# Attention and mixture-of-experts layer on eight cores: float32 maxima for the first chunk, placing by slot, exponentials for two heads

### What is the reference?

```python
q, k, v = proj(x, Wq), proj(x, Wk), proj(x, Wv)          # 16 heads of 8
q = q * cos + rotate_half(q) * sin
k = k * cos + rotate_half(k) * sin
attn = softmax(einsum('bhsd,bhtd->bhst', q, k) * 8 ** 0.5)
x = layernorm(x + merge(einsum('bhst,bhtd->bhsd', attn, v)) @ Wo.T)
scores = sigmoid(x @ gate_w.T)
_, sel = top_k(scores + expert_bias, 2)
routed = sum over the 2 selected e of down_e(relu(up_e(score_e * x)) ** 2)   # bfloat16 weights
x = layernorm(x + routed + shared_down(relu(shared_up(x)) ** 2))
```

### What was edited?

- Chunk 0 takes its maxima from float32 scores: the turned queries are masked to one pair (`masked_q`, 8 tiles made on DVE, ACT and POOL) and multiplied with the turned keys `roped` in float32. For this the rows of queries and keys are laid out as (w, dim, pair) instead of (head, dim). The matmuls and copies that placed the first four pairs are gone, and the row maxima of chunk 0 no longer wait for the parts.
- `kq_op` is filled by one transfer per slot for all eight pairs, with strided target partitions: ten for keys and the first 256 queries, six for the other 256 queries.
- A step's two heads have their scores in two banks, their 8 matmuls alternate between the halves, and one exponential of 1024 columns serves both (32 instructions instead of 64).
- All 8 PSUM banks are one pool, and every word of `PE_ORDER` names its banks. Most filler matmuls are gone.
- Some work moves between ACT, DVE and POOL (copies of sums, relus, squares, scaling of expert outputs), and every order is new. In `PE_ORDER` the down projections of chunk 0 (`y0.0`, `y1.0`) stand behind the last `pv`.

```diff
-            def place_first():
...
-                        m = mm(k_banks[i], spread_sb[rows, part, :], parts[rows, slot_k, 0:SEQ], start=False,
-                               stop=(part == 2))
+            def first_scores(n):
+                take("mf", n)
+                pe.wait_ge(*masked[n])
+                pe.wait_ge(k_roped, 1)
+                for w, b in enumerate(BANKS["mf", n]):
+                    rows = slice(HALF * w, HALF * (w + 1))
+                    m = mm(ps[:, b, :], masked_q[rows, n, :], roped[rows, 0:SEQ], start=True, stop=True)
+                m.then_inc(max_filled, 1)
+                hand("mf", n, (max_taken, n + 1))
...
+            def place_both(slot):
+                sp.wait_ge(preset, 2)
+                for x in range(2):
+                    sp.wait_ge(*(part0, part1, part2)[K_PARTS[slot]][x])
+                sp.dma_start(kq_op[slot:P:SLOTS, :, 0:SEQ + FIRST], parts[:, K_PARTS[slot], 0:SEQ + FIRST])\
+                  .then_inc(placed, 16)
...
                 for t in range(CHUNKS):
-                    m = mm(exp_ps[:, w, P * t:P * (t + 1)], kq_op[rows, j, P * t:P * (t + 1)],
-                           kq_op[rows, j, SEQ + P * c:SEQ + P * (c + 1)], start=True, stop=True)
+                    for w, b in enumerate(BANKS["ex", n]):
+                        rows = slice(HALF * w, HALF * (w + 1))
+                        m = mm(ps[:, b, P * t:P * (t + 1)], kq_op[rows, j, P * t:P * (t + 1)],
+                               kq_op[rows, j, SEQ + P * c:SEQ + P * (c + 1)], start=True, stop=True)
                 m.then_inc(exp_filled, 1)
...
-                nc.scalar.activation(probs[:, q % RING, e % 4, :], exp_ps[:, e % 2, :], ACT.Exp, scale=SCALE)\
-                    .then_inc(probs_ready, 1)
+                nc.scalar.activation(probs[:, q % RING, 2 * (n % 2):2 * (n % 2) + 2, :], two_banks("ex", n), ACT.Exp,
+                                     scale=SCALE).then_inc(probs_ready, 1)
```

More of the change, by code:

```diff
@@ L97 @@
[L97 to L100, removed]
-"""
-BANKS = (
[4 rows of a table removed]
-)
-DIRECT = (3,)
-def words(order):
-    return [(w.split(".")[0], int(w.split(".")[1])) for w in order.split()]
+rq.0 mq.1 n1.1 mq.4 c2.1 n1.0 ar.0 c2.0 n1.2 hi.0 lo.0 le.0 ng.0 le.1 le.2 le.3 hi.1 le.4 c2.2 lo.1 hi.2 lo.2
@@ new lines @@
+hi.3 lo.3 hi.4 hi.5 om.0 lo.5 hi.6 lo.6 hi.7 lo.7 e1.0 pw.0 cb.1 hi.8 lo.8 gd.0 hi.9 lo.9 bi.0 s2.0 om.2 pw.1
+e1.1 pa.0 ff.0 bi.1 sf.1 pw.2 e1.2 pa.1 bi.2 om.3 ff.2 e1.3 pw.3 sq.3 h1.3 v2.0 sf.3 p2.0 pa.3 ff.3 v2.1 p2.1
+v2.2 p2.2 v2.3 p2.3
+"""
+Y_COUNT = {(0, 0): 1, (0, 1): 2, (1, 0): 3, (1, 1): 4, (2, 0): 5, (2, 1): 6, (3, 0): 7, (3, 1): 8}
+def words(order):
+    out = []
+    for word in order.split():
+        name, _, banks = word.partition("@")
+        kind, n = name.split(".")
+        out.append((kind, int(n), tuple(int(b) for b in banks.split(",") if b)))
+    return out
@@ L117, in place @@
+BANKS = {(kind, n): banks for kind, n, banks in words(PE_ORDER) if kind != "fl"}
 def place(step):
@@ L154, in build_layer, with each, shared @@
-        BANK |= {f"ex{i}": exp_ps[:, i, :] for i in range(2)}
-        BANK |= {"pv": aux_ps[:, 0, :], "misc": aux_ps[:, 1, :]}
-        pv_ps = BANK["pv"]
+        def each(name, n=CHUNKS):
+            return [sem(f"{name}{c}") for c in range(n)]
+        def shared(name, word):
+            counts = {}
+            for engine, order in (("act", ACT_ORDER), ("dve", DVE_ORDER), ("pool", POOL_ORDER)):
+                numbers = [n for kind, n, _banks in words(order) if kind == word]
+                if numbers:
+                    by = sem(f"{name}_{engine}")
+                    counts |= {n: (by, k + 1) for k, n in enumerate(numbers)}
+            return counts
@@ new lines, in build_layer @@
+        angles_filled, first_angles, more_angles = sem("angles_filled"), sem("first_angles"), each("more_angles", 2)
+        q_filled, k_filled, q_turned, k_turned, k_roped, q_roped = (
+            sem(n) for n in ("q_filled", "k_filled", "q_turned", "k_turned", "k_roped", "q_roped"))
+        masked = shared("masked", "mq")
+        rest_filled, rest_turned, rest_roped = (sem(n) for n in ("rest_filled", "rest_turned", "rest_roped"))
+        part0, part1, part2, remain_done = (
+            shared(n, w) for n, w in (("part0", "c0"), ("part1", "c1"), ("part2", "c2"), ("remain_done", "n1")))
@@ L239, in build_layer @@
+        placed, rest_placed = sem("placed"), sem("rest_placed")
         v_filled, v_taken, woc_filled, woc_taken = (
             sem(n) for n in ("v_filled", "v_taken", "woc_filled", "woc_taken"))
[L241 to L244, removed]
@@ L245, in build_layer @@
-        rest_placed = [sem(f"rest_placed{b}") for b in range(2)]
+        gate_negated = sem("gate_negated")
         max_filled, max_taken = sem("max_filled"), sem("max_taken")
-        neg_hi, neg_lo, neg_filled, neg_taken = (sem(n) for n in ("neg_hi", "neg_lo", "neg_filled", "neg_taken"))
-        neg_placed = [sem("neg_placed0"), sem("neg_placed1")]
+        neg_hi, neg_lo, neg_taken = (shared(n, w) for n, w in (("neg_hi", "hi"), ("neg_lo", "lo"), ("neg_taken", "nr")))
+        neg_placed = each("neg_placed", NEG_RING)
@@ L260, in build_layer @@
-        score2_done, score2r_done = sem("score2_done"), sem("score2r_done")
+        gden_done, biased_done, score2_done, score2r_done, picked_done, factor_done = (
+            shared(n, w) for n, w in (("gden_done", "gd"), ("biased_done", "bi"), ("score2_done", "s2"),
+                                      ("score2r_done", "sf"), ("picked_done", "pa"), ("factor_done", "ff")))
         up_filled = [sem(f"up_filled{k}") for k in range(3)]
-        relu_done = [sem(f"relu_done{k}") for k in range(3)]
@@ L263, in build_layer @@
-        hid_done = [each(f"hid_done{k}_") for k in range(3)]
-        sh_taken, sh_squared, ys_filled, base_done = (
-            sem(n) for n in ("sh_taken", "sh_squared", "ys_filled", "base_done"))
-        y_filled, y_scaled = sem("y_filled"), sem("y_scaled")
+        relu_done = [shared(f"relu_done{k}_", f"r{k}") for k in range(3)]
+        hid_done = [shared(f"hid_done{k}_", f"h{k}") for k in range(3)]
+        sh_taken, sh_squared = shared("sh_taken", "sr"), shared("sh_squared", "sq")
+        ys_filled, base_done, y_filled = sem("ys_filled"), sem("base_done"), sem("y_filled")
@@ L267, in build_layer @@
+        y_scaled = [shared(f"y_scaled{half}_", f"s{half}") for half in range(2)]
         sum_filled, stats_done, aggr_done, eps_done, veps2_done, rstd2_done, out_done, stored = (
@@ L338, in projections @@
-            def projections():
-                pe.wait_ge(xt_loaded, 16)
-                pe.wait_ge(wk_loaded, 16)
-                for j in range(2):
-                    mm(max_ps[:, 2 * j, :], wk_sb[:, j, :], xt[:, :], start=True, stop=True).then_inc(proj_filled, 1)
-                pe.wait_ge(wq_loaded, 16)
-                for j in range(2):
-                    m = mm(max_ps[:, 2 * j + 1, 0:P], wq_sb[:, j, :], xt[:, 0:P], start=True, stop=True)
-                m.then_inc(proj_filled, 1)
@@ L375, in project_rest, with take @@
-            def project_rest(b):
-                first, n = REST[b]
-                take("misc")
-                for j in range(2):
-                    m = mm(BANK["misc"][:, n * j:n * (j + 1)], wq_sb[:, j, :], xt[:, first:first + n], start=True,
-                           stop=True)
-                m.then_inc(rest_filled, 1)
-                hand("misc", rest_turned, b + 1)
+            emptied = {b: () for b in range(8)}
+            def take(kind, n):
+                for b in BANKS[kind, n]:
+                    for by, value in emptied[b]:
+                        pe.wait_ge(by, value)
@@ new lines, in hand, with fill, angles @@
+            def hand(kind, n, *waits):
+                for b in BANKS[kind, n]:
+                    emptied[b] = waits
+            def fill(n, b):
+                for by, value in emptied[b]:
+                    pe.wait_ge(by, value)
+                for _ in range(n):
+                    mm(ps[:, b, :], warm[:, 0:P], warm[:, :], start=True, stop=True)
+            def angles(_):
+                take("an", 0)
+                pe.wait_ge(tab_loaded, 16)
+                for j, b in enumerate(BANKS["an", 0]):
+                    m = mm(ps[:, b, :], tab_sb[:, SEQ + P * j:SEQ + P * (j + 1)], tab_sb[:, 0:SEQ], start=True, stop=True)
+                m.then_inc(angles_filled, 1)
+                hand("an", 0, (first_angles, 1), (more_angles[0], 1), (more_angles[1], 1))
@@ new lines, in project_queries, with project_rest @@
+            def project_queries(_):
+                take("pq", 0)
+                pe.wait_ge(wq_loaded, 16)
+                pe.wait_ge(xt_loaded, 16)
+                for j in range(2):
+                    m = mm(bank("pq", 0)[:, FIRST * j:FIRST * (j + 1)], wq_sb[:, DIM * j:DIM * (j + 1)], xt[:, 0:FIRST],
+                           start=True, stop=True)
+                m.then_inc(q_filled, 1)
```

(131 more changed lines are left out.)

863 lines of the change are left out of this document (418 added, 445 removed), and 4 rows, old and new, of the table BANKS.

### Where does the old version spend its time?

The page is one execution under the profiler, slowest core; times in us unless marked ns, Lnnn a source line. Parts: engine busy times, 40 slices in busy tenths (PEclk is TensorE's granted clock), DMA queues, the critical chain, the costliest instruction groups (busy, mean ns, idle before and its releaser), DMA issues.

```text
span 105.1 us, 2896 instructions; the slowest of 8 cores (102.8 to 105.1 us)
## 1 busy us (share of the span) xinstructions
PE 86.6 (82%) x1146; PEld 56.2 (54%) x1146; DVE 65.0 (62%) x126; ACT 57.5 (55%) x124; POOL 40.6 (39%) x102
## 2 busy tenths in 40 slices
PE   5995359989938999749999989999898899895650
PEld 2351017543316556427676647777576687884440
DVE  5048660498920367999999998881712036698711
ACT  3244370141746457365885896689876975263000
POOL 7790088027140001001174551036652567774120
PEclk9999965599995579999999999999999999999955
DMA  2889914720223560000000000000000000000000
GB/s 50 210 271 158 108 23 51 142 57 0 36 39 58 84 95 2 2 6 5 3 8 3 0 8 0 8 0 1 0 6 6 20 6 0 6 25 0 25 0 25
DMA packets 5144, 4.06 MB, mean 39 GB/s; under 512 B 2148, under 2 KB 4476, under 8 KB 5132
## 3 DMA queue, kind: packets, MB, share of 16 engines
q1 hardware_dynamic: 3516, 2.15, 9.9%
q0 software_dynamic: 1072, 1.48, 9.4%
q10 hardware_dynamic: 544, 0.26, 0.8%
HBM read 2.91 MB, written 0.26 MB: 30 GB/s over the span
## 4 chain that ended last, share of the span: by engine, by line
PE 67%; ACT 13%; DVE 11%; issue 4%; POOL 2%; POOLq 1%; DVEq 0%; ACTq 0%
PE aux_ps L465 16%; PE exp_ps L447 10%; PE max_ps L424 6%; PE aux_ps L404 5%; ACT probs L645 5%; DVE negmax L747 3%; PE max_ps L569 3%; ACT relu_bf L672 2%; ACT kq_op L581 2%; PE max_ps L342 2%; PE aux_ps L379 2%; PE aux_ps L556 2%; PE aux_ps L552 2%; PE aux_ps L518 2%; PE exp_ps L388 2%
## 5 line engine op out<-in xcount | busy, mean ns | idle before, releaser
L747 DVE TENSOR_REDUCE negmax<-max_ps 128x2 f32<-128x1024 f32 x32 | 37.8, 1210 | 11.8 <-PE max_ps L424 11.5
L645 ACT ACTIVATE probs<-exp_ps 128x512 f32<-128x512 f32 x64 | 35.8, 597 | 12.3 <-PE exp_ps L447 11.7
L447 PE MATMUL exp_ps<-kq_op 64*128 64x128 bf16 x256 | 17.7, 226 | 1.9 <-ACT probs L645 0.9
L465 PE MATMUL aux_ps<-probs,v_op 128*32 128x128 f32 x512 | 18.6, 290 | 0.7 <-ACT probs L645 0.6
L447 PEld LDWEIGHTS exp_ps<-kq_op 64*128 64x128 bf16 x256 | 11.1, 97 | 9.2 <-ACT probs L645 3.0
L465 PEld LDWEIGHTS aux_ps<-probs,v_op 128*32 128x32 f32 x512 | 14.0, 116 | 3.0 <-ACT probs L645 1.4
L424 PE MATMUL max_ps<-kq_op 64*128 64x512 bf16 x64 | 13.1, 412 | 2.4 <-DVE negmax L747 1.4
L969 POOL TENSOR_TENSOR hid<-relu_bf 128x512 bf16<-128x512 bf16 x9 | 9.3, 1037 | 5.0 <-ACT relu_bf L672 4.9
L919 POOL CAST negpart<-negmax 128x8 bf16<-128x8 f32 (+2 forms) x9 | 1.7, 190 | 23.5 <-DVE negmax L747 23.5
L404 PE MATMUL aux_ps<-warm 128*128 128x512 bf16 x25 | 8.1, 440 | 1.0 <-ACT kq_op L581 1.0
L424 PEld LDWEIGHTS max_ps<-kq_op 64*128 64x128 bf16 x64 | 3.5, 97 | 6.1 <-issue 3.0
(11 more groups left out here) (177 smaller groups left out, 150.6 us busy)
## 6 DMA issues: line engine op xcount, KB each, us to landing
kq_op<-parts POOLq DMA_DIRECT2D x4, 160.0 KB, 4.9
post_sb<-in_post SPq DMA_DIRECT2D x1, 524.0 KB, 4.7
kq_op<-parts_q SPq DMA_DIRECT2D x8, 64.0 KB, 2.4
xt<-in_x_t SPq DMA_DIRECT2D x1, 256.0 KB, 3.4
upm<-in_up_main POOLq DMA_DIRECT2D x1, 256.0 KB, 5.2
dnm<-in_down_main POOLq DMA_DIRECT2D x1, 256.0 KB, 6.3
kq_op<-parts_q SPq DMA_DIRECT2D x8, 32.0 KB, 2.0
out_y<-y_out SPq DMA_DIRECT2D x4, 64.0 KB, 1.6
```

Of the source, the lines that this page charges most:

```text
L447: m = mm(exp_ps[:, w, P * t:P * (t + 1)], kq_op[rows, j, P * t:P * (t + 1)], kq_op[rows, j, SEQ + P * c:SEQ + P * (c + 1)], start=True, st ...
L465: m = mm(pv_ps[rows:rows + VCOLS, P * a:P * (a + 1)], v_op[:, t, 2 * pair_of(a, i) + w, :], probs[:, q % RING, j, P * t:P * (t + 1)], star ...
L645: nc.scalar.activation(probs[:, q % RING, e % 4, :], exp_ps[:, e % 2, :], ACT.Exp, scale=SCALE)\
L747: nc.vector.tensor_reduce(negmax[:, n, :], max_ps[:, 2 * (n % 2):2 * (n % 2) + 2, :], AX.X, ALU.max, negate=True).then_inc(max_taken, 1)
```

### How long did it take before?

| | us |
|---|---|
| time, median of 3 runs (106.72, 109.86, 110.45) | 109.86 |
| the profiled execution: span of its slowest core | 105.1 |
| the same, fastest core | 102.8 |
| PE busy in the span | 86.6 (82%) |
| DVE busy | 65.0 (62%) |
| ACT busy | 57.5 (55%) |
| POOL busy | 40.6 (39%) |
| mean granted TensorE clock, slowest core | 0.908 |

### What was expected?

It took TensorE as the bound after about 27 us, and a chain of dependent steps before. Span 105.1 - 2.5 (opening) - 2 - 3 (loop) + 2 (end) = 99.6 us; with 1.6 us more, 101.2 us, range 95 to 108.

### What happened to the run time?

Run time went down by 7.9%.

| kernel | time, us | cores at the higher clock: number, median span | cores at the lower clock: number, median span |
|---|---|---|---|
| before | 109.81 (106.72 to 110.45, 6 runs) | 154, 104.7 | 14, 111.7 |
| after | 98.16 (97.62 to 98.85, 6 runs) | 22, 90.6 | 26, 95.8 |

The changed kernel takes 0.921 of the time before (95% interval 0.913 to 0.928), 11.6 us less. On cores at the higher clock the gain is 104.7 - 90.6 = 14.1 us.

A forecast was written before the change was run, and what follows sets the result against it.

The forecast's parts named there:

- The loop: Steps after the opening: minus 2 us for 1024-element exponentials, minus 3 us for interleaved head halves and one PSUM pool.
- The term for the banks: In the loop: the whole PSUM as one pool, with interleaved head halves, removes some more waits, 3 us together.
- The two-head exponential: In the loop: one 1024-element exponential for two of 597 ns saves 5 us of ScalarE, counted as 2 us.
- Alternating the two row halves: In the loop: interleaved head halves, counted together with the single PSUM pool, remove waits worth 3 us.
- The opening: Before the exponentials: first maxima can start near 10 us; first exponentials' scores at 24.2 us instead of 26.65, minus 2.5.
- The price of float32: In the opening: about 0.8 us per 512-column matmul; eight steps of two take 13 us, or 10 if halves overlap.
- The end: Behind the start of the last values product, 18 us before: down projections of all chunks now follow it, plus 2 us.
- The start of the sum: Whole kernel: the 105.1 us span before, with 1.6 us added at the end as the fastest run's excess over it.
- The strongest other side: Opening: granted clock falls, float32 steps take up to 3.2 us each, first exponentials start near 36 us; end about 111 us.

### Why was the prediction right, and where it was not?

The main cause of the measured gain of 11.6 us is the way the changed kernel gives PSUM banks to the scores, together with the order of work made for it. With the old division of banks put back (two for the exponential scores, handed over one head at a time, four for the maxima) and the two-head exponential undone, the new kernel took 108.9 us; with the two-head exponential undone alone it took 99.4 us. So the banks, with a step handed over whole, are worth 9.4 us of it; the division of the banks and the handing over by head were put back together and are not told apart. On cores granted a like clock (0.916 to 0.946) the difference is 7.1 us; the rest came with a lower clock on other cores. The banks need the new order: the kernel before with maxima and exponential scores sharing six banks in turn took 114.6 us, 4.2 us more than without. With free banks TensorE can run eight score matmuls in one go, and a step ahead of ScalarE. With the old ones it ran four, waited for a 0.6 us exponential, and ran four more. Its scores for the exponentials were busy for 18.3 us instead of 12.7, and it waited for ScalarE for 5.7 us instead of 1.9.

These two figures are of the new order. In the kernel before, TensorE waited for ScalarE only 1.5 us in its loop (0.9 before these scores, 0.6 before values products). What it lost there was mostly busy time, 17.7 us for the same scores against 12.4, and its order itself put other work between the two heads of 10 of the 32 steps.

- The loop, forecast at minus 5 us (2 for the two-head exponentials, 3 for freer banks and interleaved halves), measured minus 14.75 us, from 61.45 to 46.70. The prediction counted waits that would go, 5 us in all. TensorE's idle time fell by only 2.5 us, from 6.3 to 3.8. The prediction put the change of TensorE's own busy time in the loop at nothing, and that fell by 12.2 us, from 55.1 to 42.9. Of this, 5.3 us are the scores for the exponentials: a group of four matmuls covers 0.39 us alone and eight in one go no more than that, so splitting a step by head had cost busy time. Another 4.0 us are down projections that moved behind the loop; the prediction charged them to the end and did not take them off the loop. The term for the banks was mis-sized for the same reason, 3 us against 9.4 when the old banks were put back.
- The two-head exponential, forecast at 2 us, was worth 1.3 us in the time. Its saving on ScalarE, forecast at 5 us, was 2.0 us when it alone was undone (exponentials busy for 33.4 us instead of 31.4); against the kernel before it is 4.6 us, 35.8 to 31.2.
- Alternating the two row halves brought nothing that can be seen: the scores were busy 12.4 us with it and 12.7 without.
- The opening, forecast 2.5 us shorter (first exponential scores at 24.2 us), was not shorter: medians 26.8 us after, 26.5 before, and 2.3 us longer on the core shown. This step failed. It let the first float32 scores start near 10 us, once the keys are turned; on core 3 they started at 12.95 us. And it put the end of the opening at the float32 maxima and their transfer. The maxima were in fact ready at 23.3 us, but the last placing transfer, issued at 20.2 us, landed only at 27.8. With GpSimd's expert loads moved behind the opening the placing transfer took 3.0 us instead of 7.6, the first scores came at 22.6 us, and the kernel took 93.5 us. The Trainium skill, page "DMA: Bandwidth & Descriptors", section "Issuing engines are not separate DMA queues", says that transfers started by different engines run on the same 16 DMA engines and interleave; this run agrees, since loads issued by GpSimd held up transfers issued by SyncE.
- The price of float32, up to 13 us for sixteen matmuls or 10 us at the pace of the reductions, came out at the reductions' pace: on core 3 the sixteen took 7.1 us and the eight reductions 9.1. The price of one matmul was read wrongly: the 1.93 us of the projections' float32 matmuls are of the two with 512 columns alone, about 1.0 us each and not 0.8. It did not matter: with maxima from bfloat16 the kernel took 98.5 us, as reductions of 1.22 us pace the stretch either way.
- The end, forecast 2 us longer, was 1.6 us shorter (17.0 to 15.4 us). The down projections did move there (7.4 us busy instead of 3.9), and TensorE does more in all, 11.4 us busy instead of 10.4, but in denser order and at a granted clock of 1.00 instead of 0.83. Which of the two counts for how much was not separated.
- The granted clock took part of the gain back, which no term of the prediction had. On cores that kept 0.93 to 0.94 the span is 90.6 us; 26 of 48 ran at about 0.80 and took 95.8 us, and the slowest core makes the time. That is 5.2 us.
- That the forecast of 101.2 us came 3.0 us from the measured 98.2 is partly luck, as its errors offset each other: the loop gained 9.75 us more than forecast and the end 3.6 us more, and the opening (4.8 us worse than forecast on core 3) and the clock took much of it. The start of the sum was off as well: it took the span of 105.1 us and the fastest run, while in most runs of the kernel before some core took about 108 us, so that the median time was 109.8.
- The strongest other side, a clock of half speed in the float32 stretch, did not come: core 3 was granted 1.00 from 10 to 20 us, and slower cores 0.84.

What the rest of the redesign is worth by itself (transfers by slot, float32 maxima, fewer fillers, work moved between engines) is left as one sum: with the old banks and single exponentials the time was 108.9 us against 109.8 before, and the span at the higher clock 101.1 us against 104.7, 3.6 us (at the like clock named above 98.7 against 104.5, 5.8 us).

### What carries over to other kernels?

When two engines hand PSUM back and forth, count how many banks the writer may run ahead in, before counting the cost of either instruction: the same matmuls and wide exponentials took 98.2 or 113.5 us by bank numbers alone, and with exponentials of one head 99.4 or 108.9 us by bank numbers and the size of the handed-over group. A wider instruction that holds two banks wants another pair to write into meanwhile. Shared banks paid here with an order made for them and, taken in plain turn under the old order, cost 4.2 us. Matmuls on the two row halves overlap only if both halves are ready together, so look at where an order or a wait splits them. Where an opening ends with a transfer, look at what else is in flight then: moving 736 KB of weights that are needed some 40 us later was worth 4.7 us.

### What did the runs show of the hardware?

The lower clock comes in pairs of cores. In every run of the changed kernel cores 0 and 1, 2 and 3, 4 and 5, 6 and 7 were both near 0.80 or both at 0.93 or more (13 of 24 pairs low), often with the other pair of the same die untouched, as cores 1 and 2 above. In the windows of core 1 it shows as 0.84 from 10 to 20 us and 0.79 to 0.81 from 40 us to the end; the two levels of the clock are 1.2 and 2.4 GHz, and this mean lies between them:

```profile
40.00:60.00 20.00, 19.06 (x401) 13.46 (x391) 16.29 (x23) 14.99 (x20) 2.36 (x9) 0.81 0.02 4
60.00:80.00 20.00, 20.00 (x358) 16.74 (x354) 15.52 (x50) 14.46 (x26) 5.60 (x20) 0.81 0.01 3
```

It is not tied to float32 (7 of 20 pairs low without it), and the kernel before shows it too, on 14 of 168 cores. What sets it was not found. The Trainium skill, page "TensorE: Matmul & The Clock Gate", Part 1, tells of a limiter that takes a whole die to 13/16 of the full clock. The level agrees (13/16 is 0.81, and core 1 was granted 0.81 from 40 to 80 us), the extent does not: here single pairs of a die fell and the other pair kept its clock, and the measurement decides.
